# Attention contexts as whole f32 products on the array's column halves, with turns and outputs in row halves

## Time and profile before

| what | value |
|---|---|
| timed runs | 2066.87, 2073.51, 2074.04 us (median 2073.51) |
| profiled execution, its span | 2067.8 us |
| TensorE busy | 1793.5 us (87%) |
| VectorE busy | 1595.5 us (77%) |
| ScalarE busy | 1344.5 us (65%) |
| GpSimd busy | 706.0 us (34%) |
| mean granted TensorE clock | 0.928 (1.00 in the steady part of the attention) |

### The profile page before, as it was taken

How to read it: one execution, slowest core, us unless ns; L and a number is a source line. 1 busy time by engine, 2 the same in 40 slices (tenths; PEclk the granted TensorE clock), 3 DMA queues, 4 the chain that set the end, 5 groups by cost and what they waited for, 6 DMA issues and landing times. The chain is left out here.

```text
span 2067.8 us, 37433 instructions
## 1 busy us (share of the span) xinstructions
PE 1793.5 (87%) x12604; PEld 1437.4 (70%) x12604; DVE 1595.5 (77%) x4173; ACT 1344.5 (65%) x3106; POOL 706.0 (34%) x666
## 2 busy tenths in 40 slices
PE   8999999999999999997387587999899998942782
PEld 6777777777777777776277345888688877722772
DVE  6999999999999999995675675777577766668324
ACT  6888888888888888885456465666366643521323
POOL 0111121111111111121247603999189951000572
PEclk9999999999999999999699788999999999965886
DMA  7000000000000000003175300000000000040444
GB/s 238 1 2 1 1 2 1 1 2 1 1 2 1 1 2 1 2 1 95 28 126 137 74 7 1 1 1 1 1 1 1 1 1 5 2 140 13 110 87 94
DMA packets 64928, 61.52 MB, mean 30 GB/s; under 512 B 10698, under 2 KB 54708, under 8 KB 64612
## 3 DMA queue, kind: packets, MB, share of 16 engines
q1 hardware_dynamic: 52276, 41.50, 6.8%
q0 software_dynamic: 10384, 16.59, 5.0%
q10 hardware_dynamic: 2080, 1.05, 0.2%
HBM read 40.12 MB, written 18.73 MB: 28 GB/s over the span
## 5 line engine op out<-in xcount | busy, mean ns | idle before, releaser
L188 POOL TENSOR_TENSOR x<-x,scaled 128x512 f32<-128x512 f32 x128 | 167.6, 1309 | 784.8 <-DVE scaled L500 784.8
L486 DVE TENSOR_TENSOR probT<-turn_ps,probT 128x512 fp32r<-128x512 f32 x512 | 335.6, 687 | 58.8 <-ACT probT L384 52.0
L399 ACT ACTIVATE prob<-prob,negmax 128x512 f32<-128x512 f32 x512 | 374.0, 736 | 4.3 <-DVE negmax L480 4.3
L480 DVE CUSTOM_DVE_ANT_0 prob<-score_ps,bias 128x512 f32<-128x512 f32 x512 | 341.0, 684 | 1.7 <-issue 0.9
L384 ACT CAST probT<-turn_ps 128x512 fp32r<-128x512 f32 x512 | 282.4, 595 | 10.6 <-PE turn_ps L273 1.9
L303 PE MATMUL work_ps<-probT,val 128*128 128x512 f32 x1024 | 258.5, 394 | 1.2 <-DVE probT L486 1.1
L259 PE MATMUL score_ps<-k,q 64*128 64x512 f32 x1536 | 228.5, 417 | 2.8 <-DVE negmax L480 2.1
L303 PEld LDWEIGHTS work_ps<-probT,val 128*128 128x128 f32 x1024 | 187.5, 188 | 42.0 <-DVE probT L486 3.0
L259 PEld LDWEIGHTS score_ps<-k,q 64*128 64x128 f32 x1536 | 128.0, 188 | 52.5 <-DVE negmax L480 37.4
L318 PE MATMUL work_ps<-wo,ctxT 128*128 128x128 f32 x1024 | 146.1, 286 | 0.7 <-ACT ctxT L391 0.7
L318 PEld LDWEIGHTS work_ps<-wo,ctxT 128*128 128x128 f32 x1024 | 123.9, 191 | 26.8 <-issue 22.8
(11 more groups left out here) (514 smaller groups left out, 4319.6 us busy)
## 6 DMA issues: line engine op xcount, KB each, us to landing
ew<-L_ffn_fc_weight SPq DMA_DIRECT2D x32, 256.0 KB, 3.4
bias<-bias_line SPq DMA_DIRECT2D x16, 448.0 KB, 8.8
mid_rows<-row SPq DMA_DIRECT2D x40, 128.5 KB, 3.8
last_rows<-row SPq DMA_DIRECT2D x40, 64.0 KB
rows_dram<-qk SPq DMA_DIRECT2D x1, 2304.0 KB, 18.8
x_rows<-x SPq DMA_DIRECT2D x4, 512.0 KB, 6.8
acc_dram<-zero POOLq DMA_DIRECT2D x1, 2048.0 KB, 16.2
out<-x SPq DMA_DIRECT2D x4, 512.0 KB
```

The source lines that it names most:

```text
L188: pool.tensor_tensor(mine, mine, scaled[a][:, :, :], ALU.add).then_inc(added, 1)
L399: act.activation(mine, mine, ACT.Exp, bias=negmax[p % 2][:, i, a:a + 1], scale=-1.0, accum_out=total[p % 4][:, i, a:a + 1]).then_inc(exp_d ...
L480: dve.tensor_tensor_reduce(prob[p % 2][a][:, i, :], score_ps[i % 2][a][:, :], bias[:, h, first:first + SEQ][:, ::-1], -1.0, 3.0e38, ALU.ad ...
L486: dve.tensor_tensor(turned(1, g), as_turned(g), turned(0, g).bitcast(F32), ALU.subtract).then_inc(turned_lo, 1)
```

```diff
-        probT = two("probT", [P, QT, SEQ], F32R)
-        val = two("val", [P, QT, GROUP, 2 * D_KV], F32R)
-        ctxT = two("ctxT", [P, SEQ])
+        probT = core.sb(st, "probT", [P, QT, 2, SEQ])
+        val = two("val", [P, QT, GROUP, D_KV])
+        ctxT = core.sb(st, "ctxT", [P, SEQ])
...
+        of_bank = lambda r: turn_ps[r][:, :].rearrange("p (a t q) -> p a t q", a=2, t=QT)
+        turned = lambda c, r: probT[:, c, :, :].rearrange("p a (t r q) -> p a t r q", t=QT, r=2)[:, :, :, r, :]
...
+                if h == 2:
+                    sp.dma_start(wo[:, :, :], ins["L0_attn_Wo"].rearrange("(n p) d -> p n d", p=P)).then_inc(wo_in, 16)
...
+            def keys(p):
                 if is_pair(p):
                     if p % PAIRS == 0:
                         pe.wait_ge(x_lo, batch_of(p) + 1)
-                    if p >= 1:
-                        pe.wait_ge(val_lo, p)
+                    if p >= 3:
+                        pe.wait_ge(scaled_ready, 2 * (p - 3) + 2)
+                    elif p >= 1:
+                        pe.wait_ge(k_lo, p)
                     if p in (0, 2):
-                        pe.wait_ge(w_lo, 1 if p == 0 else 4)
-                    project(work[0], wq, p)
-
-            def keys(p):
+                        pe.wait_ge(w_lo, 2 if p == 0 else 5)
+                    project(work[1], wk, p, k_done)
...
-            def turn_halves(p, g):
+            def turn(p, c):
 
                 if is_pair(p):
-                    a, c = g // QT, g % QT
                     if c == 0:
-                        pe.wait_ge(exp_done[a], QT * (p + 1))
-                    pe.wait_ge(turned_lo, 8 * p + g)
-                    for k in range(2):
+                        pe.wait_ge(exp_done, 8 * (p + 1))
+                    if p >= 1 or c >= 1:
+                        pe.wait_ge(turned_by_act, QT * p + c)
+                        pe.wait_ge(turned_by_dve, QT * p + c)
+                    for a in range(2):
                         for t in range(QT):
                             for r in range(2):
-                                mm = pe.transpose(of_bank(turn_ps[r])[:, k, t, :], prob[p % 2][a][half_of(r), t, tile_of(c + k)],
-                                                  ident[half_of(r), half_of(r)])
-                    mm.then_inc(turn_done, 2)
-
-            def turn(p, g):
+                                mm = pe.transpose(of_bank(r)[:, a, t, :], prob[p % 2][a][half_of(r), t, tile_of(c)], ident[half_of(r), half_of(r)])
+                    mm.then_inc(turn_done, 1)
+
+            def context(p, c):
+
                 if is_pair(p):
-                    a, c = g // QT, g % QT
                     if c == 0:
-                        pe.wait_ge(exp_done[a], QT * (p + 1))
-                    if p >= 1 or g >= 2:
-                        pe.wait_ge(turned_lo, 8 * p + g - 1)
-                    for t in range(QT):
-                        mm = pe.transpose(turn_ps[g % 2][:, tile_of(t)], prob[p % 2][a][:, t, tile_of(c)], ident[:, :])
-                    mm.then_inc(turn_done, 1)
-
-            def context(p, a):
-
-                if is_pair(p):
-                    if a == 1:
-                        pe.wait_ge(scaled_ready, 2 * p + 1)
-                    elif p + 2 < STEPS:
-                        pe.wait_ge(qk_lo, 2 * (p + 2) + 1)
-                    else:
-                        pe.wait_ge(ctx_ready, 2 * (p - 1) + 1)
-                    if a == 0 and p % 2 == 0:
-                        pe.wait_ge(val_lo, p + 2)
-                    for c in range(QT):
-                        g = QT * a + c
-                        pe.wait_ge(turned_lo, 8 * p + (g | 1 if by_halves(g) else g) + 1)
-                        for n in range(2):
-                            mm = pe.matmul(work[a][:, :], val[p // 2 % 2][:, c, p % 2 * 2 + a, :], probT[n][:, c, :],
-                                           start=(c == 0 and n == 0), stop=(c == QT - 1 and n == 1))
-                    mm.then_inc(ctx_done, 1)
-
-            def add_head(p, a):
-                if is_pair(p):
-                    pe.wait_ge(ctx_ready, 2 * p + a + 1)
-                    if a == 0:
                         if p + 2 < STEPS:
-                            pe.wait_ge(qk_lo, 2 * (p + 2) + 2)
+                            pe.wait_ge(k_lo, p + 3)
                         else:
                             pe.wait_ge(scaled_ready, 2 * p)
-                    if p == 0 and a == 0:
-                        pe.wait_ge(wo_in, 32)
+                        if p % 2 == 0:
+                            pe.wait_ge(val_ready, p + 2)
+                    pe.wait_ge(turned_by_act, QT * p + c + 1)
+                    pe.wait_ge(turned_by_dve, QT * p + c + 1)
+                    for a in range(2):
+                        mm = pe.matmul(work[1][head(a), :], val[p // 2 % 2][:, c, p % 2 * 2 + a, :], probT[:, c, a, :], start=(c == 0), stop=(c == QT - 1))
+                    mm.then_inc(ctx_done, 1)
+
+            def add_heads(p):
+
+                if is_pair(p):
+                    pe.wait_ge(ctx_ready, p + 1)
+                    if p + 2 < STEPS:
+                        pe.wait_ge(val_ready, p + 3)
+                    else:
+                        pe.wait_ge(scaled_ready, 2 * p - 1)
+                    if p == 0:
+                        pe.wait_ge(wo_in, 16)
                     for t in range(QT):
-                        mm = pe.matmul(work[1][:, tile_of(t)], ctxT[a][:, tile_of(t)], wo[:, 2 * (p % PAIRS) + a, :], start=True, stop=True)
+                        for a in range(2):
+                            mm = pe.matmul(work[a][:, tile_of(t)], ctxT[head(a), tile_of(t)], wo[head(a), p % PAIRS, :], start=True, stop=True)
                     mm.then_inc(sum_done, 1)
...
             def step(s):
+                turn(s - 1, 0)
+                values(s)
+                scores(s, 1)
                 turn(s - 1, 1)
-                add_head(s - 2, 1)
+                add_heads(s - 2)
+                scores(s, 2)
+                turn(s - 1, 2)
+                keys(s + 1)
                 queries(s + 1)
+                scores(s, 3)
+                turn(s - 1, 3)
+                for c in range(QT):
+                    context(s - 1, c)
                 turn_next_rows(s)
-                turn_halves(s - 1, 2)
-                scores(s, 2)
-                scores(s, 3)
-                keys(s + 1)
-                context(s - 1, 0)
-                turn_halves(s - 1, 4)
                 scores(s + 1, 0)
-                scores(s + 1, 1)
-                add_head(s - 1, 0)
-                turn(s - 1, 6)
-                turn(s - 1, 7)
-                values(s + 1)
-                context(s - 1, 1)
-                turn(s, 0)
...
+            def turn(p, c):
                 if is_pair(p):
-                    act.wait_ge(turn_done, 8 * p + g + 1)
-                    if g % QT == 0 and (g or p >= 1):
-                        act.wait_ge(ctx_done, 2 * p + g // QT)
-                    act.copy(turned(0, g), as_turned(g)).then_inc(turned_hi, 1)
-
-            def copy_context(p, a):
+                    act.wait_ge(turn_done, QT * p + c + 1)
+                    if p >= 1:
+                        act.wait_ge(ctx_done, QT * (p - 1) + c + 1)
+                    act.copy(turned(c, 0), of_bank(0)).then_inc(turned_by_act, 1)
+
+            def copy_context(p):
                 if is_pair(p):
-                    act.wait_ge(ctx_done, 2 * p + a + 1)
+                    act.wait_ge(ctx_done, QT * (p + 1))
                     if p >= 1:
-                        act.wait_ge(sum_done, 2 * (p - 1) + a + 1)
-                    act.copy(ctxT[a][:, :], work[a][:, :]).then_inc(ctx_ready, 1)
+                        act.wait_ge(sum_done, p)
+                    act.copy(ctxT[:, :], work[1][:, :]).then_inc(ctx_ready, 1)
...
             def step(s):    # ScalarE
+                copy_context(s - 2)
+                copy_next_rows(s - 1)
+                copy_values(s)
+                turn(s - 1, 1)
                 exps(s, 0, 0)
-                copy_values(s)
-                exps(s - 1, 3, 1)
-                copy_context(s - 2, 1)
-                turn(s - 1, 0)
-                turn(s - 1, 1)
                 exps(s, 0, 1)
                 exps(s, 1, 0)
-                copy_qk(s + 1, 0)
-                copy_next_rows(s)
+                copy_k(s + 1)
                 turn(s - 1, 2)
+                copy_q(s + 1)
+                exps(s, 1, 1)
+                exps(s, 2, 0)
+                exps(s, 2, 1)
                 turn(s - 1, 3)
-                exps(s, 1, 1)
-                copy_qk(s + 1, 1)
-                copy_context(s - 1, 0)
-                turn(s - 1, 4)
-                exps(s, 2, 0)
-                turn(s - 1, 5)
-                exps(s, 2, 1)
                 exps(s, 3, 0)
-                turn(s - 1, 6)
-                turn(s - 1, 7)
+                exps(s, 3, 1)
+                turn(s, 0)
...
```

(184 more changed lines are left out.)

## The result

| what | before | after |
|---|---|---|
| median of the timed runs (four each) | 2071.91 us (2066.87 to 2074.04) | 1986.51 us (1985.10 to 1990.19) |
| ratio | | 0.9585, 95% interval 0.9558 to 0.9612 |
| profiled execution: its own time, its span | (not given), 2067.8 us | 1987.07 us, 1985.1 us |
| VectorE busy | 1595.5 us | 1395.0 us |
| ScalarE busy | 1344.5 us | 1174.5 us |

The kernel became 4.15% faster, and the time is saved in the attention: the next layer starts 82.8 us earlier, and what follows takes 1112.8 us against 1112.7. The last attention matmuls of the kernel before end at 951.8 us, later than the 930 us named further up.

A forecast was written before the change was run, and what follows sets the result against it. TensorE, busy 198.7 of 200 us, was taken to bound the attention. Terms summed to -1.65 us a step, less 0.2 for waits; 64 x 1.45 - 5 = 88 us less gave 1985 us, range 1950 to 2065.

The forecast's parts named there:

- the relief of VectorE and ScalarE: Per attention step VectorE loses five 0.69 us operations and ScalarE five copies; off the path, both with slack against TensorE.
- Column halves overlap: In the contexts, sixteen plain f32 matmuls overlapped in column halves take about 3.7 us, against 7.2 in turn; no row showed it.
- that case: f32 products on column halves run one after the other: context 7.2 us, step +1.85, kernel about 2190; slower had chance 0.23.
- contexts -0.2: Both heads' contexts per step, as plain f32 matmuls overlapped in column halves: about 3.7 us, -0.2.
- outputs -0.9: Both heads' outputs per step, overlapping as two row tiles: 1.98 us to 1.1, -0.9.
- turns -0.56 us: Two of four pairs of turns per step change from whole rows, 0.80 us, to row halves, 0.52: -0.56 us.
- Waits: Per step, 0.2 us given back as TensorE nears the chains through k, the last exponential and the copies of turned blocks.
- The drain: At the end of the attention, one more step of draining costs 5 us.

## Why the prediction came out at the right time, with three terms mis-sized

Predicted were 1985 us, 88 less than before; measured are 1986.5, 85.4 less by the medians.

- **What sets the end.** The prediction read TensorE as the engine that sets the step, because it was busy 198.7 of 200 us, and took the relief of VectorE and ScalarE as worth nothing by itself. This held: in the old kernel with the copies of turned blocks on those two engines cut to eight columns the kernel took 2057.9 us, 14.7 less, and the step went from 14.28 to 14.25 us. Every change to TensorE's blocks in the new kernel, however, reached the end almost in full (219 us by the steps, 216.5 by the time, where the contexts had one column half). The relief was a condition of the gain all the same: VectorE was busy for about 13.3 us of an old step, which would not fit into the new 12.66 (an estimate from its 185.7 us in 200).
- **Column halves overlap.** This was the step that the prediction called open, with a chance of 0.74 for a faster kernel. It held: sixteen f32 matmuls of 512 columns take 3.58 us on two column halves and 7.01 us on one, and with one half the kernel takes 2203 us (one run), slower than before. The price named for that case, 2190 us, was close as well. The Trainium skill, "TensorEngine Tiling (Array Packing)", section "Key Properties", says that tiles of the array load and multiply independently of one another; the 7.01 against 3.58 us here agree.
- **The sum of a step.** Predicted were contexts -0.2, outputs -0.9 and turns -0.56 us. From block starts: contexts 3.79 to 3.58 (-0.21); outputs 1.87 to 0.86 (-1.01); turns 2.71 to 2.31 (-0.40; in the new kernel a turn takes 0.49 us ahead of the halved outputs, near the reckoned 0.52, but 0.58 to 0.65 ahead of the other blocks). The prediction kept scores, values, keys and queries as they were; together they became 0.21 us shorter. Waits add 0.2 to 0.3, as allowed for: the keys wait for the scaled outputs. The step went from 14.28 to 12.66 us, -1.62 where -1.45 was reckoned. The main cause of the outcome is this shorter TensorE step, 63 x 1.62 = 102 us, and its largest part is the two heads' outputs running at once on row halves. With the outputs alone on one row half the kernel took 2045.5 us, with the turns alone in whole rows 2083.4: each of the three halvings is needed for the whole gain, and without those of the contexts or of the turns nothing is left of it.
- **The term that was missed: the batch steps.** The prediction charged nothing for the turning of the next batch's rows. It costs 4.56 us in each of seven steps, against 1.18 before, so 7 x 3.38 = 24 us of the gain were given back. In one such step the parts are 0.59 us of turning, a gap of 2.45 us in which the rows' high part waits its turn in ScalarE's order, and 1.5 us because TensorE then works for 4.58 us at a granted clock of 0.63 (for about 3 us of it 0.50, the lower level of 1.2 GHz). With the turns in whole rows, two such steps kept the full clock behind the same gap, and they were 1.55 us shorter than the others. With the turning and copying of these rows left out the new kernel took 1957.0 us, 29.5 less.
- **The drain** was reckoned as 5 us more; fill and drain together became about 5 us shorter (82.8 us at the next layer's start, less 102 and plus 24). The larger gain per step (64 x 0.17 = 11 us) and the shorter drain (10 us from what was reckoned) paid for the 24 us of the missed batch steps. That the total came within 2 us was luck: three of its terms were off, and their errors cancelled.

## What to carry to other kernels

When one engine is full from end to end, price a change by that engine's blocks, start to start, and check the reliefs of the others only for new waits. Two f32 products that each need half of the array's columns or rows can cost little more than one when they are put on different halves (here both heads' contexts took 3.58 us, and 7.01 on one half), which can make splitting operands into parts superfluous. Then look at the rare steps: a chain of copies that only they have can leave TensorE idle (here for 2.4 us), and the idle gap can be charged a second time by the clock behind it (here 1.5 us).

## What the runs showed of the hardware that was not expected

- A change between halved and whole array cost time on both sides when the turns were made in whole rows: scores of 0.80 us took 0.88 to 0.90 ahead of a whole-row turn, and that turn 1.02 us ahead of row halves against 0.85 ahead of a whole-array block. The Trainium skill, "TensorEngine Tiling (Array Packing)", section "Key Properties", says that a change of the tiling mode drains TensorE; these 0.08 to 0.17 us agree with it. In this order of blocks, whole-row turns cost 1.60 us a step, where 0.85 were expected from the lengths of the turns alone.
- After 2.45 us with almost no matmul, at full clock before, the granted clock was 0.90 in the first microsecond of work and 0.50 in the next three; a block of scores took 1.44 us there instead of 0.81. With the turns in whole rows, the clock stayed at 1.00 behind two of seven gaps of 2.38 us with the same work around them; no run shows why.
- When both heads' outputs used the same row half, one score matmul started 0.11 us ahead of the last two of the sixteen output matmuls, though it stands behind them in TensorE's order.
